# Softmax sums from a ones column of the values, and the maximum subtracted on DVE in plain self attention

**Trace summary.** How to read it: one execution, slowest core, us unless ns; L and a number is a source line. 1 busy time by engine, 2 the same in 40 slices (tenths; PEclk the granted TensorE clock), 3 DMA queues, 4 the chain that set the end, 5 groups by cost and what they waited for, 6 DMA issues and landing times.

```text
span 293.1 us, 5195 instructions; the slowest of 8 cores (288.4 to 293.1 us)
## 1 busy us (share of the span) xinstructions
PE 238.7 (81%) x1770; PEld 198.0 (68%) x1770; DVE 180.6 (62%) x469; ACT 139.0 (47%) x405; POOL 27.2 (9%) x68
## 2 busy tenths in 40 slices
PE   1997699759999999973694997999877777799576
PEld 1765468539999998752473786788865554579365
DVE  2556589666778676677658984433563764589510
ACT  2281179425444454467612994326270280378411
POOL 0003100020000000022112440100000101000010
PEclk9998799956999999997556555799999995599859
DMA  5999999996199999992000000000000000000000
GB/s 133 254 214 295 298 275 315 312 301 201 65 282 276 311 289 306 298 320 81 0 2 1 1 3 0 1 2 0 0 2 0 0 3 0 0 3 2 0 0 18
DMA packets 23033, 35.67 MB, mean 122 GB/s; under 512 B 1960, under 2 KB 19568, under 8 KB 22384
## 3 DMA queue, kind: packets, MB, share of 16 engines
q1 hardware_dynamic: 23008, 35.35, 40.6%
HBM read 35.23 MB, written 0.11 MB: 121 GB/s over the span
## 4 chain that ended last, share of the span: by engine, by line
PE 48%; DVE 15%; ACT 14%; issue 12%; DMA 7%; POOL 2%; SPq 0%; ACTq 0%; DVEq 0%; POOLq 0%
PE ring L596 9%; ACT P L871 8%; PE ring L755 8%; DMA late_w<-in_L_xattn_e_w_dram 6%; PE attn_out L766 5%; PE ring L734 4%; PE turned L678 4%; PE ring L655 4%; ACT P L881 3%; PE attn_out L741 3%; PE attn_out L714 2%; ACT P_turned L892 2%; DVE P_turned L1192 2%; DVE negm L1165 2%; DMA attn_w<-in_L_xattn_sa_wk_dram 2%
## 5 line engine op out<-in xcount | busy, mean ns | idle before, releaser
L678 PE MATMUL turned<-ident,P 112*125 112x112 f32 (+1 forms) x208 | 41.8, 323 | 5.7 <-ACT P L881 2.8
L678 PEld LDWEIGHTS turned<-ident,P 112*125 112x125 f32 (+1 forms) x208 | 32.9, 206 | 15.6 <-DVE P_turned L1192 5.7
L871 ACT ACTIVATE P<-ring,negm 112x112 f32<-112x112 f32 (+1 forms) x80 | 34.7, 448 | 17.0 <-DVE negm L1165 16.3
L755 PEld LDWEIGHTS ring<-hT,late_w 128*128 128x128 f32 x256 | 33.7, 206 | 1.0 <-DMA late_w<-in_L_xattn_e_w_dram 0.8
L755 PE MATMUL ring<-hT,late_w 128*128 128x112 f32 x256 | 33.6, 288 | 0.4 <-DMA late_w<-in_L_xattn_e_w_dram 0.4
L1165 DVE TENSOR_REDUCE negm<-ring 112x1 f32<-112x375 f32 (+1 forms) x44 | 24.5, 561 | 10.6 <-PE ring L663 5.5
L1192 DVE TENSOR_TENSOR P_turned<-turned,P_turned 125x336 f16<-125x336 f32 (+1 forms) x44 | 23.4, 532 | 7.5 <-ACT P_turned L892 7.5
L655 PE MATMUL ring<-keys_context_plain,keys_self 128*112 128x375 f16 x96 | 23.6, 364 | 3.9 <-DVE keys_self L1111 3.5
L972 POOL TENSOR_TENSOR nrm<-nrm,neghalf 112x1 f32<-112x1 f32 x11 | 6.2, 568 | 196.6 <-DVE nrm L1037 196.6
L892 ACT ACTIVATE P_turned<-turned 125x336 f16<-125x336 f32 (+1 forms) x44 | 21.0, 478 | 2.3 <-PE turned L678 2.2
L871 ACT ACTIVATE P<-ring,negm,dmul 112x112 f32<-112x112 f32 (+1 forms) x32 | 17.6, 561 | 7.0 <-POOL negm L980 7.0
(11 more groups left out here) (170 smaller groups left out, 461.1 us busy)
## 6 DMA issues: line engine op xcount, KB each, us to landing
late_w<-in_L_xattn_e_w_dram SPq DMA_DIRECT2D x16, 1024.0 KB, 12.7
ff_w<-in_L_xattn_ff_w_dram SPq DMA_DIRECT2D x1, 2048.0 KB, 20.3
late_w<-in_L_xattn_wkv_dram SPq DMA_DIRECT2D x1, 2048.0 KB, 15.6
rows<-in_rows_dram SPq DMA_DIRECT2D x1, 1680.0 KB, 17.4
ff_w<-in_L_xattn_ff_w_dram SPq DMA_DIRECT2D x1, 1024.0 KB, 17.6
late_w<-in_L_xattn_wq_dram SPq DMA_DIRECT2D x1, 1024.0 KB, 11.7
late_w<-in_L_xattn_wo_dram SPq DMA_DIRECT2D x1, 1024.0 KB, 17.8
late_w<-in_L_xattn_fc_w_dram SPq DMA_DIRECT2D x1, 1024.0 KB, 13.3
```

The lines of the kernel that those rows point to most:

```text
L678: last = pe.transpose(TP[j % 2][0:w, i * T:(i + 1) * T], P[0:T, j % NP, i * w:(i + 1) * w], ident[0:T, 0:T])
L755: last = pe.matmul(to[:, i * T:(i + 1) * T], expert[e % SLOTS][0][:, kt, m * 128:(m + 1) * 128], hT[:, kt, :], start=False, stop=i == GM - ...
L871: last = act.activation(P[0:T, j % NP, cs], frm[0:T, cs], ACT.Exp, bias=negm[:, j % 4, i:i + 1], scale=scale, accum_out=sums[:, parity(L), ...
```

**Old kernel.**

| | before |
|---|---|
| median of 3 runs | 293.83 us |
| profiled execution | 294.99 us, span of its slowest core 293.1 us |
| cores | 288.4 to 293.1 us, granted clock 0.842 to 0.864 |
| busy | PE 238.7 us, DVE 180.6 us, ACT 139.0 us, POOL 27.2 us |
| chain of waits | PE 48%, DVE 15%, ACT 14%, issue 12%, DMA 7% |
| exponents of the plain layers on ACT | 112x112: 48 of 365 ns, 112x375: 32 of 572 ns, 80 accumulator reads of 210 ns |
| one slot of four exponents in the chain of waits (from 232.91 us) | 1.35 us |
| high half on ACT, 112x448 | 560 ns |
| 15 to 26 us (L0 self) | PE 9.35, DVE 7.24, ACT 7.09 us busy of 11.00 |
| 231 to 243 us (L3 self) | PE 9.43, DVE 7.18, ACT 7.71 us busy of 12.00 |
| 253 to 275 us (L3 cross) | PE 19.95, DVE 17.87, ACT 17.18 us busy of 22.00 |

**Reference program.**

```python
def _attend(q, k, v, causal):
    scores = jnp.einsum('bhqd,bhkd->bhqk', q, k) * HD ** (-0.5)
    if causal:
        scores = jnp.where(jnp.tril(jnp.ones((sq, sk), bool)), scores, -jnp.inf)
    w = jax.nn.softmax(scores, axis=-1)
    return jnp.einsum('bhqk,bhkd->bqhd', w, v)
# L0: x = ln(x + attn(x, x, causal)); x = ln(x + attn(x, ctx)); x = ln(x + moe(x))
# L1: quantized self and cross attention, GEGLU;  L2: self attention, heads of 64
# L3: x += attn(ln(x), causal); x += attn(ln(x), ctx); x += mlp(ln(x))
```

**Modification.** In the plain attentions the values get a 17th column per head: ones in the high half, zeros in the low one. The product then brings the row sum with the output, `fin` reads it, inverts it and scales; `rs` and the accumulator outputs of these layers are gone. In plain self attention (`lowered`) DVE subtracts the maximum itself, into `P` in SBUF, which frees the scores bank, and ACT takes one exponent over all four heads in place. The V halves of these layers are now written with gaps, 16 of every 17 columns.

```diff
-    "plain": "... s3 mx3 rs0 te0 ex2 | tp1 av0 te1 ex3 | tp2 av1 te2 fin0 rs1 |"
+    "plain": "... s3 mx3 te0 ex2 | tp1 av0 te1 ex3 | tp2 av1 te2 fin0 |"
...
+        self.summed = kind == "attn" and not quant
+        self.lowered = self.summed and not cross
+        self.pitch = self.hd + 1 if self.summed else self.hd
...
+        vP = sb("values_summed", [T, 2, H, HD + 1], F16)
-        vC = sb("values_context", [MC, C, 2, D], F16)
+        vC = sb("values_context", [MC, C, 2, H, HD + 1], F16)
...
 # TensorE, tp
+                        elif L.lowered:
+                            pe.wait_ge(s["exp_done"], plan.lowered["mx", L.name, n] + 1)
 # TensorE, av
-                                        v = vC[:, c, lv, vs] if L.cross else vS[:, lv, vs]
-                                    last = pe.matmul(O[half][:, ho * L.hd:(ho + 1) * L.hd], p, v, ...)
+                                        v = vC[:, c, lv, h, :] if L.cross else vP[:, lv, h, :]
+                                    last = pe.matmul(O[half][:, ho * L.pitch:(ho + 1) * L.pitch], p, v, ...)
 # ACT, ex
+                        if L.lowered:
+                            wait_emptied(act, ("s", L.name, n))
+                            act.activation(P[0:T, j % NP, 0:L.per * T], P[0:T, j % NP, 0:L.per * T], ACT.Exp).then_inc(s["exp_done"], 1)
+                            continue
...
+                            total = None if L.summed else sums[:, parity(L), h:h + 1]
                             last = act.activation(P[0:T, j % NP, cs], frm[0:T, cs], ACT.Exp, bias=negm[:, j % 4, i:i + 1], scale=scale,
-                                                  accum_out=sums[:, parity(L), h:h + 1])
+                                                  accum_out=total)
 # DVE, start
+                for i in range(2):
+                    dve.memset(vP[:, i, :, HD:HD + 1], 1.0 - i)
+                    dve.memset(vC[:, :, i, :, HD:HD + 1], 1.0 - i)
 # DVE, mx
+                        elif L.lowered:
+                            link(dve.tensor_reduce(negm[:, j % 4, 0:L.per], src, AX.X, ALU.max, negate=True))
+                            if j >= NP:
+                                dve.wait_ge(s["tp_done"], j - NP + 1)
+                            dve.tensor_tensor(P[0:T, j % NP, 0:L.per * T].rearrange("p (h k) -> p h k", h=L.per), src,
+                                              negm[:, j % 4, 0:L.per].unsqueeze(2).to_broadcast([T, L.per, T]), ALU.add
+                                              ).then_inc(ring_mark(scores), 1)
 # DVE, fin
+                        elif L.summed:
+                            dve.wait_ge(s["av_done"], last_slot + 1)
+                            both = src.rearrange("p (h d) -> p h d", h=nh)
+                            link(dve.reciprocal(rout[:, hs].unsqueeze(2), both[:, :, HD:HD + 1]))
+                            ins = dve.tensor_tensor(Osb[:, half, 0:w].rearrange("p (h d) -> p h d", h=nh), both[:, :, 0:HD],
+                                                    rout[:, hs].unsqueeze(2).to_broadcast([T, nh, HD]), ALU.mult)
```

More of the change, by code:

```diff
@@ L150, in attention_steps @@
             n = i - lags[-1][1]
-            if not L.quant and i in (half + 2, L.slots + 2):
-                out.append(("rs", L, i // half - 1))
             if n == half:
@@ L252, in __init__ @@
         self.int = self.order(lambda k, L: k in ("q", "k", "ve", "kce", "vce") and bool(L.quant))
+        self.biased = self.order(lambda k, L: k == "ex" and not L.lowered)
+        self.lowered = self.order(lambda k, L: k == "mx" and L.lowered)
         self.raw_mask = self.order(lambda k, L: k == "k" and bool(L.quant))
@@ L372, in network @@
         vS = sb("values_self", [T, 2, H * HD2], F16)
+        vP = sb("values_summed", [T, 2, H, HD + 1], F16)
         vSI = sb("values_self_int", [T, D], BF16)
         kT = sb("keys_context_plain", [128, 2, KT, M], F16)
-        vC = sb("values_context", [MC, C, 2, D], F16)
+        vC = sb("values_context", [MC, C, 2, H, HD + 1], F16)
         kTI = kT[:, 0].bitcast(BF16)
-        vCI = vC[:, :, 0, :].bitcast(BF16)
+        vCI = vC[:].bitcast(BF16)
         P = sb("P", [128, NP, 4 * T])
@@ L412, in network @@
             "ring_full", "xb_done", "pool_chain", "dve_chain", "act_chain", "stat_done", "rstd_done", "xn_done", "ctok_normed",
-            "part_done", "clipped", "int_done", "int_act", "q_masked", "max_done", "rq_done", "rc_done", "whole_max", "scaled_dve",
+            "part_done", "clipped", "int_done", "int_act", "exp_done", "q_masked", "max_done", "rq_done", "rc_done", "whole_max", "scaled_dve",
             "scaled_act", "tp_done", "tp_hi", "turned", "av_done",
@@ L438, in wait_bank, with heads_of, wait_negm_free @@
                 eng.wait_ge(ring_free[u % NRING], u // NRING)
+        def heads_of(ap):
+            return ap.rearrange("p (h d) -> p h d", h=H)
+        def wait_negm_free(eng, j):
+            if j >= 4 and not layer_of[slot_before(j, 4)[1]].lowered:
+                wait_emptied(eng, slot_before(j, 4))
         def wait_x(eng, L):
@@ L710, in _ @@
                                     if L.quant:
-                                        v = vCI[:, c, vs] if L.cross else vSI[:, vs]
-                                    else:
-                                        v = vC[:, c, lv, vs] if L.cross else vS[:, lv, vs]
-                                    last = pe.matmul(O[half][:, ho * L.hd:(ho + 1) * L.hd], p, v, start=c == 0 and ti == 0,
+                                        v = vCI[:, c, 0, h, 0:HD] if L.cross else vSI[:, vs]
+                                    elif L.wide:
+                                        v = vS[:, lv, vs]
+                                    else:
+                                        v = vC[:, c, lv, h, :] if L.cross else vP[:, lv, h, :]
+                                    last = pe.matmul(O[half][:, ho * L.pitch:(ho + 1) * L.pitch], p, v, start=c == 0 and ti == 0,
                                                      stop=c == L.chunks - 1 and ti == len(terms) - 1)
@@ L833, in _ @@
                         wait_full(act, ("v", L.name))
-                        act.activation(vS[:, 0, 0:D], ring_bank(("v", L.name))[0:T, 0:D], ACT.Copy).then_inc(s["part_done"], 1)
+                        act.activation(vP[:, 0, :, 0:HD], heads_of(ring_bank(("v", L.name))[0:T, 0:D]), ACT.Copy).then_inc(s["part_done"], 1)
                     elif kind == "kce":
@@ L842, in _ @@
                         wait_full(act, ("vc", L.name, c))
-                        act.activation(vC[:, c, 0, :], ring_bank(("vc", L.name, c))[0:MC, 0:D], ACT.Copy
+                        act.activation(vC[:, c, 0, :, 0:HD], heads_of(ring_bank(("vc", L.name, c))[0:MC, 0:D]), ACT.Copy
                                        ).then_inc(s["part_done"], 1)
@@ L862, in _ @@
                         frm = ring_bank(("s", L.name, n))
-                        act.wait_ge(s["max_done"], j + 1)
+                        if L.lowered:
+                            wait_emptied(act, ("s", L.name, n))
+                            act.activation(P[0:T, j % NP, 0:L.per * T], P[0:T, j % NP, 0:L.per * T], ACT.Exp).then_inc(s["exp_done"], 1)
+                            continue
+                        act.wait_ge(s["max_done"], plan.biased[key] + 1)
                         if j >= NP:
@@ L977, in _ @@
                         pool.wait_ge(s["whole_max"], plan.quant_max[key] + 1)
-                        if j >= 4:
-                            wait_emptied(pool, slot_before(j, 4))
+                        wait_negm_free(pool, j)
                         pool.tensor_scalar(negm[:, j % 4, 0:L.per], negmax[:, j % 4, 0:L.per],
@@ L1084, in _ @@
                         elif kind == "vce":
-                            ins = dve.tensor_scalar(vCI[:, a[0], :], r, MAGIC, None, ALU.subtract)
+                            ins = dve.tensor_scalar(vCI[:, a[0], 0, :, 0:HD], heads_of(r), MAGIC, None, ALU.subtract)
                         elif kind == "kce":
@@ L1137, in _ @@
                         if kind == "ve":
-                            hi, lo, src = vS[:, 0, 0:D], vS[:, 1, 0:D], b[0:T, 0:D]
+                            hi, lo, src = vP[:, 0, :, 0:HD], vP[:, 1, :, 0:HD], heads_of(b[0:T, 0:D])
                         elif kind == "vce":
-                            hi, lo, src = vC[:, a[0], 0, :], vC[:, a[0], 1, :], b[0:MC, 0:D]
+                            hi, lo, src = vC[:, a[0], 0, :, 0:HD], vC[:, a[0], 1, :, 0:HD], heads_of(b[0:MC, 0:D])
                         else:
@@ L1156, in _ @@
                         wait_full(dve, scores)
-                        if j >= 4:
-                            wait_emptied(dve, slot_before(j, 4))
+                        wait_negm_free(dve, j)
                         src = ring_bank(scores)[0:T, 0:scores_in(L, n)].rearrange("p (h k) -> p h k", h=L.per)
@@ L1161, in _ @@
                             if plan.quant_max[key] >= 4:
-                                dve.wait_ge(s["max_done"], j - 3)
```

(5 more changed lines are left out.)

**Outcome.** New time over old: 1.0053, so slower.

The changed kernel takes 295.92 us (median of 20 runs) beside 294.16 us of the kernel before on the same chips: a ratio of 1.0053, interval 1.0041 to 1.0065, or about 1.6 us more (1.2 to 1.9). The ratio leaves out runs in which a group of cores was granted a lower clock, four of these 20 at 310.9 to 314.7 us, which is why it gives less than the difference of the two medians. Timed once more, later, it came to 1.0041, interval 1.0015 to 1.0066.

The account below looks back on a forecast made before the run. DVE was taken to become the limit of the self attentions. Terms: 0.9 (L3) + 1.1 (L0) + 0.8 (reciprocals) - 0.4 (cross tails) = 2.4 us, shaded to 2.0, giving 295.8 us, range 293.6 to 297.4.

Parts of the forecast that it names:

- DVE becomes the limit of the self attentions: L0 and L3 self attention: DVE's added passes over 448 columns give it about 2.5 us more per layer, making it the limit.
- L0 about 1.1 us later: L0 self attention: the tables, for which ACT already idled 0.95 us, also stand behind DVE's added passes, about 1.1 us later.
- Both delays pass to the end: L0 and L3 self-attention delays reach the kernel's end: nothing else fills those chains, and expert transfers shift too.
- L3 about 0.9 us later: L3 self attention, replayed with DVE's added passes: the last product starts about 0.9 us later.
- The third scores come no earlier: L3 self attention: the third slot's scores gain nothing, since V's matmuls fill TensorE until then.
- The first low half was to come about 1.0 us later: L3 self attention: the third and fourth maxima with their passes hold back the first low half by about 1.0 us.
- The following slots regain nothing: L3 self attention: slots after the delayed first low half recover none of the delay; last product about 0.9 us later.
- The reciprocal behind the last product: Final scaling: its 0.19 us reciprocal and a link follow the last product, about 0.2 us in each of four layers, 0.8 us.
- the shorter tail: Cross attention of L0 and L3: 0.2 us taken off per layer for the tail, 0.4 us in the sum.
- The dropped accumulator read gives back almost nothing: Cross attention: score groups start 1.05 us apart with TensorE full, so dropping the accumulator read gains almost nothing.
- the strongest way to be faster: Self attentions: freed ACT time shortens each chain by 0.8 us, DVE's passes fall into idle gaps; about -1.2 us, 292.6 us.
- 2.4 us shaded to 2.0 us: Whole kernel: the summed slowdown of 2.4 us was lowered to 2.0 us because a replay tends to overlap too little.

**Why the prediction held, and which of its steps missed.**

The forecast was 2.0 us slower, from DVE's added passes in the self attentions and from reciprocals behind the last products; measured are about 1.6 us (ratio 1.0053, 1.0041 to 1.0065). **The main cause is DVE's subtraction of the maximum in the two plain self attentions.** Without it but with the rest of the change, and the maximum still taken, the kernel took 292.21 us, a ratio of 0.9924; with the ones column alone, and one exponent per head as before, 292.44 us, a ratio of 0.9942. The change thus joins a gain of 1.7 us (the ones column) to a loss of about 3.3 us (the difference of 1.0053 and 0.9942, 1.1%; 2.5 to 4.0 us by the two intervals).

- **DVE becomes the limit of the self attentions: right.** DVE's four subtractions of 0.62 us stand in the one queue with maxima and low halves. The first product waits for a low half behind the fourth slot's passes; with that one step moved ahead of them, L3's last product came 0.51 us earlier and the kernel fell from 1.0053 to 0.9988. The Trainium skill (VectorE: DVE Perf Modes, The perf-mode tier table) lists a tensor_tensor with an operand in PSUM and a tensor_reduce at the base rate alone. The trace agrees: 0.62 us for either over the same 448 columns.
- **L0 about 1.1 us later, through the tables on DVE: right.** 11.96 to 12.91 us from first maximum to last product, 0.95 us. ACT's first pass over the context's keys, which waits for the tables, starts 7.99 us behind the first maximum, where it was 6.79 us. In the kernel with the low half moved it still started at 8.13 us, and L0 gained nothing.
- **Both delays pass to the end: right** as far as the start of L3. From L0's last scaling to L3's first maximum it is 206.9 us before and 206.6 us with the change.
- **L3 about 0.9 us later: the mis-sized term.** It was 0.39 us (9.41 to 9.80 us). Three of its steps missed; the rows below are of the kernel before.
  - "The third scores come no earlier, since V's matmuls fill TensorE until then": the third maximum starts 3.18 us behind the first (235.75 - 232.57 us), where it was 3.34 us (235.34 - 232.00 us). Before, the weight load ahead of the third scores waited for the last exponent (234.16 us). With the change that load waits for nothing and starts 1.82 us behind the first maximum (it was 2.16 us), right behind V's matmuls, so they are the limit only now. The ones column alone has the same 3.18 us, so this is its gain, and not one of the subtraction.
  - The first low half was to come about 1.0 us later. It starts 5.90 us behind the first maximum, where it was 5.32 us (237.32 - 232.00 us), so 0.58 us: besides the third scores, the reciprocal that stood ahead of it for 0.10 us is gone, and passes that do not depend on each other start 0.54 us apart (237.93 and 238.47 us), though each takes 0.62 us.
  - "The following slots regain nothing": the first product is 0.61 us later, the third 0.28 us (8.55 to 8.83 us), the last 0.39 us. Before, the third slot's high half stood behind the fourth slot's four exponents with their reads on ACT, and started 0.30 us after its transposes had ended (238.35 + 0.57 us; 239.22 us). With the change it starts 0.04 us after them. The first half's scaling, now with its reciprocal, takes about 0.1 us of this back.

```profile
232.65 0.35 ACT L871 ACTIVATE P<-ring,negm 112x112 f32<-112x112 f32 x1 [2.21 <-DVE negm L1165]
...
233.66 0.36 ACT L871 ACTIVATE P<-ring,negm 112x112 f32<-112x112 f32 x1
...
234.16 0.13 PEld L650 LDWEIGHTS ring<-causal,ident 112*112 112x112 bf16 x1 [0.38 <-ACT P L871]
...
235.34 0.62 DVE L1165 TENSOR_REDUCE negm<-ring 112x4 f32<-112x448 f32 x1 [1.35 <-PE ring L663]
...
238.04 0.45 PE L714 MATMUL attn_out<-values_self,P_turned 112*128 112x16 f16 x12 [1.02 <-DVE P_turned L1192]
...
238.35 0.57 PE L678 MATMUL turned<-ident,P 112*112 112x112 f32 x4
...
239.22 0.60 ACT L892 ACTIVATE P_turned<-turned 112x448 f16<-112x448 f32 x1
...
240.54 0.46 PE L714 MATMUL attn_out<-values_self,P_turned 112*128 112x16 f16 x12 [0.44 <-DVE P_turned L1192]
...
266.50 0.51 DVE L1192 TENSOR_TENSOR P_turned<-turned,P_turned 125x336 f16<-125x336 f32 x1 [0.20 <-ACT P_turned L892]
```

- **The reciprocal behind the last product, 0.2 us in each layer: right in the self attentions**, 0.57 to 0.77 us in L3 and 0.57 to 0.74 us in L0. In the cross attentions the net is 0.07 us (from the last maximum to the scaling 4.35 to 4.42 us), close to the 0.2 us set against 0.2 us for the shorter tail; without the reciprocal it is 4.17 us, so 0.25 us of cost met a gain of 0.18 us (4.35 to 4.17 us).
- **"The dropped accumulator read gives back almost nothing" in cross attention: wrong.** The rows that this rested on, scores 1.05 us apart with TensorE full, still read the same, but they were two slots out of sixteen. Compared at the same clock, L3's cross stage went from 18.05 to 17.70 us between its first and last maximum, 0.35 us (on the cores that come to it 7.2 us behind the self attention; the others take 6.6 us for that, at a higher clock); in L0 the commonest lengths are 18.05 us before, and 17.70 or 18.26 us with the change, by the clock there. In L3 0.18 us of it lie between the second and the fifth maximum, and the gap from the sixth to the seventh fell from 1.91 to 1.82 us; before, every second low half in the steady stretch had waited 0.18 to 0.20 us for ACT (the last row above), which no longer happens. Two rows out of the regular part were taken for the whole stage.
- **What the forecast had as the strongest way to be faster,** ACT's freed time shortening the self chains, is real, but comes with the ones column alone: L3's stretch fell to 8.95 us, with four exponents in 1.09 us instead of 1.37 us (before, 232.65 to 234.02 us) and without the reciprocals between the low halves. Merging the four exponents into one of 0.54 us adds nothing to that (8.96 us). The change paid 0.62 us and a link on DVE per slot for it.
- **The clock was left out of the sum, and it is as large as a term of it.** The path alone, with the clock held equal, gives against the kernel before 0.95 + 0.39 + 0.37 (two scalings) + 0.14 (two cross tails) - 0.70 (two cross stages) = 1.15 us; measured are 1.6 us. Against the ones column alone it gives 0.99 + 0.85 + 0.03 = 1.87 us; measured are 3.3 us. The rest lies in code that no edit touched. Against the ones column alone, the way from L3's self attention to the first maximum of its cross attention takes 7.20 us on all eight cores instead of 6.58 us on five, L3's MLP 13.26 instead of 12.38 us, and L0's cross stage 18.26 instead of 17.70 us, while L3's cross stage gives 0.44 us back (18.14 to 17.70 us). Against the kernel before, the stretch ahead of L3's first cross maximum (6.88 to 7.20 us) and L0's cross stage (18.05 to 18.26 us) grew and the MLP did not (13.34 and 13.26 us). The granted clock behind L3's self attention and over its MLP was 0.50 (all of it at 1.2 GHz) and 0.63, against 0.67 and 0.76 when the first low half was moved ahead. A delay of 2.39 us by idle additions cost about 4.1 us in the same way, so a longer chain brings the extra cost without any subtraction. Why the clock stays low there was not settled. What the executions show is that it did on all 24 cores where L3's chain from first maximum to scaling took 10.58 us or more, and on 16 of 40 where it took 10.08 us or less. The Trainium skill (TensorE: Matmul & The Clock Gate, What's actually happening) ties the clock to how busy the array has been and says that the monitor isn't aligned with the start of a kernel; the trace agrees as far as it shows this, since cores with one program range from 0.842 to 0.864.

That the total came so close is partly luck, as errors offset each other. The terms added up to 2.4 us. They had 0.5 us too much in L3, 0.15 us too much in L0 and nearly 0.3 us too much for each of the two cross layers; about 0.5 us came back from what was no term, the clock by all signs. The last step, 2.4 us shaded to 2.0 us because a replay overlaps too little, had the right direction and no row behind it.

**What to carry to other kernels.**

Split a change that has two parts before judging it: here the column of ones in the values was worth 1.7 us by itself, and moving the subtraction to DVE, so that four exponents become one, cost about 3.3 us. Fewer instructions on an engine help only while that engine ends the chain; look at which engine comes next in line, and at the order in its queue, before giving it work. A stage of many slots is read from its first to its last slot, not from two regular ones in the middle. An engine's longer idle time is not a delay by itself, as it may only have finished earlier: measure from a fixed event to the start of the work that waits.

**What the runs showed of the hardware that was not expected.**

- An exponent with an accumulator read costs more than its own row tells: four of 112x112 took 1.37 us with their reads and 1.09 us without, though a read overlaps the next exponent.
- A chain 1.9 us longer (subtraction) and one 2.4 us longer (idle additions) raised the time by about 3.3 us (2.5 to 4.0) and 4.1 us (3.0 to 5.3), with a lower granted clock in later stages. Moving one step, which shortened one chain by 0.5 us, lowered the time by 1.9 us. Differences of this size cannot be priced by the median alone; the stretches have to be read one by one.
- DVE passes over 448 columns that each take 0.62 us start 0.54 us apart when nothing links them, and 0.65 us apart (237.28 and 237.93 us) with a link between them.
